# Layer-norm statistics spread over self-attention, and K's second part by a subtraction, in a two-layer cross-attention kernel

## Chip, cores, metric

One core of one Trainium2 chip. The metric is the device time of one execution in microseconds (us).

## The reference

Two cross-attention layers over 8 sequences of 56 tokens (x, 128 channels) and 8 contexts of 1500 rows (128 channels), 16 heads of 8 channels:

```python
q = _ln(latents, sa_ln_g, sa_ln_b)
x = latents + _mha(q, q, sa_in_w, sa_in_b, sa_out_w, sa_out_b)      # self-attention
qc = _ln(x, ca_q_ln_g, ca_q_ln_b)
kv = _ln(tokens, ca_kv_ln_g, ca_kv_ln_b)
x = x + _mha(qc, kv, ca_in_w, ca_in_b, ca_out_w, ca_out_b)          # cross-attention, layer 0
x = _fuse_moe(x, ...)         # norm, router, top 2 of 8 experts of 512, GELU
...
xn = layer_norm(x, ln_gamma, ln_beta)                               # layer 1
q = xn @ bit_quant(Wq).T + bq
k = context @ bit_quant(Wk).T + bk
v = context @ bit_quant(Wv).T + bv
scores = jnp.einsum('bqhd,bkhd->bhqk', q, k) * SCALE
x = residual + (softmax(scores) @ v @ bit_quant(Wo).T + bo)
# bit_quant: gamma = mean(|W|), weights rounded to -1, 0, 1 times gamma
```

## The kernel before

The work is written out by hand for each engine, in program order, with semaphores between engines. TensorE (PE) does products and transposes, ScalarE (ACT) evacuates PSUM and takes exponentials, VectorE (DVE) takes statistics, maxima and divisions, GpSimd (POOL) normalises context and makes parts of K, SyncE (SP) issues most DMAs.

A *unit* is one batch of one layer: u0, u1 and so on. A unit's context is normalised (12 chunks of 125 rows, in *thirds* of four), transposed (`transpose_ctx`, a third at a time into the bank MI), projected to K (`project_k`, thirds of 500 columns) and V (`project_v`). K is kept in fp32 (`kf`) and split into three bf16 parts (`ksplit`): the first is a rounded evacuation by ScalarE; POOL subtracts it from kf (`k_rest`, giving `kr`); VectorE casts that rest (`k_second_part`); POOL subtracts again (`k_third_part`). When all three exist SP copies them into `kst` (`restack`), whose rows serve as the operand of the scores.

The program has these stages on the way to the steady state:

1. Warming products (`keep_busy`: 128x256 products whose result nobody reads), token norm, q, k, v of self-attention.
2. Self-attention in SA_STEPS = 12 steps. In step i TensorE does in order: scores of batch i (while i < 8), the piece of SA_PIECES[i], transposes of batch i-1, the turn forth of batch i-4 (`on` to `attnT`), values of batch i-2, the second piece, the turn back of batch i-3 (`transpose_po`). VectorE in step i: maximum and subtraction of batch i, then `normalise` (the division) of batch i-3, K's second part of a third, then context work. POOL: `spread_q` makes the block-diagonal query mask of a batch (`qbd`), the rest is context and K work. The pieces are:

```python
SA_PIECES = {2: (("t", 0, 0), ("t", 0, 1)), 3: (("t", 0, 2),), 4: (("k", 0, 0),), 5: (("k", 0, 1),),
             6: (("k", 0, 2),), 7: (("t", 1, 0),), 8: (("t", 1, 1),), 9: (("t", 1, 2),)}
```

("t" a third's context transposes, "k" a third of K; then unit and third.) Today POOL normalises unit 1's context in its steps 4, 5 and 6, and VectorE normalises unit 0's.

3. Output projection of self-attention (four token tiles, each a bias product of one row and a product), K of unit 1, the second token norm, queries and their split in three bf16 parts, `load_qall` (six DMAs), `place_q`.
4. START_TILES = 18 maximum tiles of u0 (`max_tile` on TensorE, `reduce_tile` on VectorE), with V of u0 and the context of unit 2 between them; the row of maxima goes by DMA into the query operand (`shift`).
5. `run_windows(0)`: eight windows of 12 steps; a window does scores, exponentials and values of its unit, maximum tiles of the next, K of the one after. Then experts, then eight windows of layer 1.

The mean of |W| for the quantised layer is a sum on VectorE (`wabs`) and one product on TensorE (`gam`); today they stand before the first window, and the weights are made from window 4 on (TERNARY_AT).

Of the kernel before, what the change touches and what calls it, by code (L numbers as in the profile page):

```python
# [93 lines left out]
SPLIT2_AT = ((1, 11), (2, 0), (2, 1))  # L94
TERNARY_AT = ((4, 5), (4, 6), (4, 7), (4, 9), (4, 10), (4, 11), (5, 4), (5, 5), (5, 6), (5, 7), (5, 9))
# [82 lines left out]
def build_kernel(nc, x_in, ctx_in, ctxT_in, watt_in, vec_in, rows_in, rwT_in, w1T_in, w2T_in, b2_in,  # L178
                 ident_in, mask_in, out):
    with ExitStack() as ctx:  # L180
# [14 lines left out]
        MX_APART = MI[0:MROWS * 4, 0:L].bitcast(BF16)  # L195
        OT = ST[:, FORTH_STEP % 2, 1, 4 * PC:4 * PC + L]
# [292 lines left out]
        def _(pool):  # L489
# [46 lines left out]
            def k_third_part(n, i):  # L536
                pool.wait_ge(k2_done, n.count(3, i + 1))
# [43 lines left out]
            for i in range(SA_STEPS):  # L581
                if i == 0:
                    ctx_rstd(u0)
                if i + 2 < B:
                    spread_q(i + 2)
                if i == 3:
                    ctx_rstd(u1)
                if i == 8:
                    ctx_rstd(u0 + 2)
                if i in (4, 5, 6):  # L590
                    ctx_normalise(u1, (i - 4,))
                if i in (9, 10):
                    ctx_normalise(u0 + 2, (i - 9,))
# [4 lines left out]
                for kind, unit, third in SA_PIECES.get(i - 3, ()):  # L598
                    if kind == "k":
                        k_third_part(u0, third)  # L600
            token_rstd(1)
            ctx_normalise(u0 + 2, (2,))
            k_parts(u1, None)
# [9 lines left out]
        def _(act):  # L613
# [19 lines left out]
            def evac_k(n, i, bank=MI):  # L633
# [6 lines left out]
                wait(act, kr_done, n.count(3, i - 2))  # L640
                c = slice(THIRD * i, THIRD * (i + 1))
# [156 lines left out]
        def _(dve):  # L798
# [83 lines left out]
            def k_second_part(n, i):  # L882
                dve.wait_ge(kr_done, n.count(3, i + 1))
                c = slice(THIRD * i, THIRD * (i + 1))
                nc.vector.tensor_copy(ksplit[n.par][:, 1, c], kr[:, c]).then_inc(k2_done, 1)  # L885
# [33 lines left out]
            def normalise(back, full, rden_sem, done, full_at, rden_at, par):  # L919

                dve.wait_ge(full, full_at)
                heads = back[0:L, 0:H * VW].rearrange("q (h x) -> q h x", x=VW)
# [111 lines left out]
            def window(n):  # L1034
# [4 lines left out]
                for k in range(STEPS):  # L1039
# [57 lines left out]
            token_gain(0)  # L1097
            dve.wait_ge(ld_mask, 16)
            dve.wait_ge(sa_qp_full, 1)
            nc.vector.tensor_scalar(q_sa[:], MI[:, 0:N], bias_q(0), None, ALU.add).then_inc(sa_q, 1)  # L1100
            ctx_stats(u0, every)
            dve.wait_ge(cstat_ready, u0.count(1, 1))
            ctx_aggregate(u0)

            for i in range(SA_STEPS):
# [11 lines left out]
                if 0 <= i - 3 < B:  # L1117
                    normalise(SM[:, 1], sa_pot, sa_rden, sa_norm, i - 2, i - 2, (i - 3) % 2)
# [25 lines left out]
            split_q(0)  # L1144
            ctx_stats(u0 + 3, range(5, NCH))
            dve.wait_ge(cstat_ready, (u0 + 3).count(1, 1))
            ctx_aggregate(u0 + 3)
            nc.vector.tensor_reduce(wabs[:], watt[:, 2], AX.X, ALU.add, apply_absolute_value=True
                                    ).then_inc(wabs_ready, 1)
# [4 lines left out]
            for j in range(START_TILES):  # L1154
# [3 lines left out]
                if j in (1, 4, 7):  # L1158
                    k_second_part(first + 1, j // 3)
                if j == TILES // 2 - 1:  # L1160
                    max_parts(first, 0)
            dve.wait_ge(gam_full, 1)
            nc.vector.tensor_copy(gam[:], MI[:, 0:4]).then_inc(gam_ready, 1)
# [45 lines left out]
        def _(pe):  # L1209
# [27 lines left out]
            def project_out(n, done, prev=None):  # L1237
# [4 lines left out]
                for i, t in enumerate(OUT_PARTS[n]):  # L1242
                    tile = bank[0:TP, D * i:D * (i + 1)]
# [454 lines left out]
```

## Time and profile before

| | |
|---|---|
| median of 2 runs | 560.3 us (559.13 to 561.46) |
| profiled execution | 565.21 us, span 563.4 us, mean granted clock 0.956 |
| TensorE busy | 521.5 us (93%) |
| VectorE busy | 388.4 us (69%) |
| ScalarE busy | 334.4 us (59%) |
| GpSimd busy | 221.7 us (39%) |

The span is the time from the first to the last instruction of the profiled execution. Busy times are sums over the span. The granted clock is the share of the full TensorE clock that the chip allowed; 0.5 is the lower of its two levels (1.2 of 2.4 GHz).

### The profile page before, as it was taken

What the parts mean: (1) busy time and instruction counts of PE and PEld (TensorE: products, weight loads), DVE (VectorE), ACT (ScalarE), POOL (GpSimd) and SP (SyncE); (2) the same over time, 40 slices, a digit from 0 to 9 for tenths busy, and PEclk for the clock granted to TensorE, in tenths of its full rate; (3) what the DMA queues carried; (4) which work ended last, traced back from release to release, by engine and by line L of the source; (5) the groups of instructions that cost most, each with busy time, mean ns of one, the idle gap of its engine ahead of it and who ended that gap; (6) DMA issues with size and microseconds to landing.
All of it is one profiled execution on the core that took longest, in us unless ns stands there. A gap on an engine that the chain in (4) does not pass through costs nothing.

```text
span 563.4 us, 16349 instructions
## 1 busy us (share of the span) xinstructions
PE 521.5 (93%) x6692; PEld 391.6 (70%) x6692; DVE 388.4 (69%) x978; ACT 334.4 (59%) x527; POOL 221.7 (39%) x217
## 2 busy tenths in 40 slices
PE   7898857989999999999989999999999999999996
PEld 5786444667676767676767998867767676676775
DVE  4846687788887978878731535887877778686631
ACT  2356214567777676757676453476766767674473
POOL 5599823847685949405060200040414314040000
PEclk9899667899999999999999999999999999998798
DMA  5110727245555544363829301006475553735000
GB/s 161 51 57 22 189 62 158 84 96 143 120 143 116 141 119 125 87 178 88 223 53 239 116 2 31 2 1 161 108 179 111 149 143 88 188 85 128 1 10 9
DMA packets 37885, 58.69 MB, mean 104 GB/s; under 512 B 17972, under 2 KB 21420, under 8 KB 37812
## 3 DMA queue, kind: packets, MB, share of 16 engines
q1 hardware_dynamic: 37492, 57.60, 40.5%
q8 instruction: 53, 0.87, 0.6%
q14 instruction: 20, 0.16, 0.1%
q10 hardware_dynamic: 320, 0.06, 0.1%
HBM read 17.81 MB, written 0.23 MB: 32 GB/s over the span
## 4 chain that ended last, share of the span: by engine, by line
PE 71%; DVE 18%; DMA 4%; ACT 2%; SPq 2%; issue 2%; POOL 0%; DVEq 0%; ACTq 0%
PE PO L1398 15%; PE SM L1383 14%; DVE mxp L890 12%; PE ST L1355 11%; PE MI L1304 7%; PE ST L1586 4%; PE ST L1576 4%; PE MI L1294 3%; PE SM L1494 2%; DMA cxs<-in_ctx 2%; PE MI L1283 2%; PE MI L1330 2%; DMA xT<-in_ctxT 1%; ACT pts L678 1%; DVE cstat L862 1%
## 5 line engine op out<-in xcount | busy, mean ns | idle before, releaser
L890 DVE TENSOR_REDUCE mxp<-SM 112x1 f32<-112x500 f32 x374 | 240.5, 673 | 75.2 <-PE SM L1383 74.2
L678 ACT ACTIVATE pts<-ST 128x896 f32<-128x896 f32 x192 | 171.5, 913 | 33.0 <-PE ST L1355 32.6
L1383 PE MATMUL SM<-kst,qst 96*112 96x500 bf16 x374 | 144.7, 406 | 11.5 <-DVE mxp L890 9.2
L534 POOL TENSOR_TENSOR kr<-kf,ksplit 128x500 f32<-128x500 f32 x48 | 56.0, 1169 | 176.1 <-ACT ksplit L643 176.1
L1355 PEld LDWEIGHTS ST<-qst,kst 98*128 98x128 bf16 x1536 | 97.6, 101 | 28.1 <-issue 5.4
L1355 PE MATMUL ST<-qst,kst 98*128 98x112 bf16 x1536 | 109.0, 215 | 0.9 <-DMA qst<-mrow 0.9
L1398 PE MATMUL PO<-pts,vaug 125*32 125x112 f32 x3072 | 99.5, 267 | 2.2 <-ACT pts L678 1.9
L1383 PEld LDWEIGHTS SM<-kst,qst 96*112 96x112 bf16 x374 | 46.0, 130 | 61.2 <-DVE mxp L890 47.3
L1398 PEld LDWEIGHTS PO<-pts,vaug 125*32 125x32 f32 x3072 | 71.0, 111 | 14.9 <-ACT pts L678 5.3
L525 POOL TENSOR_SCALAR cxs<-cxs,cmv,crstd 125x128 f32<-125x128 f32 x84 | 67.1, 818 | 0.0
L539 POOL TENSOR_TENSOR ksplit<-kr,ksplit 128x500 bf16<-128x500 f32 x48 | 54.4, 1134 | 16.4 <-DVE ksplit L885 16.4
L655 ACT ACTIVATE vaug<-MI 125x512 f32<-125x512 f32 x48 | 28.7, 598 | 53.4 <-PE MI L1304 53.4
L642 ACT ACTIVATE kf<-MI,vec 128x500 f32<-128x500 f32 x46 | 31.2, 678 | 37.7 <-PE MI L1294 37.7
L1304 PEld LDWEIGHTS MI<-watt,xT 128*125 128x125 f32 x384 | 50.7, 193 | 3.1 <-ACT vaug L655 1.5
L1304 PE MATMUL MI<-watt,xT 128*125 128x128 f32 x384 | 51.8, 279 | 0.3 <-ACT vaug L655 0.3
L1294 PE MATMUL MI<-xT,watt 128*128 128x500 f32 x92 | 48.7, 611 | 1.1 <-ACT ksplit L643 0.8
L776 ACT ACTIVATE moe<-ST,vec 128x224 f32<-128x224 f32 x64 | 28.5, 448 | 34.6 <-PE ST L1576 33.5
L885 DVE CAST ksplit<-kr 128x500 bf16<-128x500 f32 x48 | 33.1, 690 | 10.1 <-POOL kr L534 10.1
L643 ACT ACTIVATE ksplit<-MI,vec 128x500 bf16<-128x500 f32 x46 | 30.8, 670 | 0.0
L518 POOL TENSOR_TENSOR crstd<-cvar,half_neg 125x12 f32<-125x12 f32 x8 | 18.3, 2288 | 21.7 <-DVE cvar L872 21.7
L630 ACT ACTIVATE xT<-MI,vec 128x500 f32<-128x500 f32 x24 | 18.4, 767 | 11.3 <-PE MI L1283 11.3
L513 POOL TENSOR_TENSOR xrstd<-xvar,half_neg 112x2 f32<-112x2 f32 (+1 forms) x6 | 4.9, 810 | 50.9 <-DVE xvar L816 50.9
(161 smaller groups left out, 543.8 us busy)
## 6 DMA issues: line engine op xcount, KB each, us to landing
kst<-ksplit SPq DMA_DIRECT2D x192, 187.5 KB, 3.6
cxs<-in_ctx SPq DMA_DIRECT2D x8, 750.0 KB
xT<-in_ctxT SPq DMA_DIRECT2D x8, 750.0 KB, 6.6
qst<-qall SPq DMA_DIRECT2D x56, 21.0 KB, 1.9
watt<-in_watt SPq DMA_DIRECT2D x1, 768.0 KB, 5.2
cxs<-in_w1T SPq DMA_DIRECT2D x3, 256.0 KB, 5.4
cxs<-in_w2T SPq DMA_DIRECT2D x3, 256.0 KB, 6.5
pts<-in_w1T SPq DMA_DIRECT2D x3, 256.0 KB, 5.0
```

The lines of the kernel that those rows point to most:

```text
L525: last = nc.gpsimd.tensor_scalar(cx[n.par][:, c], cx[n.par][:, c], cmv[n.par][:, c, 0:1], crstd[n.par][:, c:c + 1], ALU.subtract, ALU.mult)
L534: nc.gpsimd.tensor_tensor(kr[:, c], kf[:, c], ksplit[n.par][:, 0, c], ALU.subtract).then_inc(kr_done, 1)
L539: nc.gpsimd.tensor_tensor(ksplit[n.par][:, 2, c], kr[:, c], ksplit[n.par][:, 1, c], ALU.subtract).then_inc(k3_done, 1)
L642: nc.scalar.activation(kf[:, c], bank[:, 0:THIRD], ACT.Identity, bias=bias_k(n.s + 1)).then_inc(k_evac, 1)
L678: nc.scalar.activation(PT[:, k % PTB], ST[:, k % 2, :, 0:4 * PC], ACT.Exp, scale=SCALE).then_inc(exp_done, 1)
L885: nc.vector.tensor_copy(ksplit[n.par][:, 1, c], kr[:, c]).then_inc(k2_done, 1)
L890: nc.vector.tensor_reduce(mxp[:, j // 3, j % 3:j % 3 + 1], tile_bank(j, banks), AX.X, ALU.max).then_inc(sm_red, 1)
L1294: mm(bank[:, 0:THIRD], watt[:, n.s + 1, 1], xT[n.par][:, THIRD * i:THIRD * (i + 1)], start=True, stop=True).then_inc(kp_full, 1)
L1304: last = mm(MI[0:KC, D * c:D * (c + 1)], xT[n.par][:, at:at + KC], watt[:, n.s + 1, 2], start=True, stop=True)
L1355: last = mm(ST[:, k % 2, cc, PC * p:PC * (p + 1)], kst[n.par][:, 4 * half + p, at:at + 128], qst[n.par][:, 4 * half + p], start=True, stop ...
L1383: mm(tile_bank(j, banks), qst[n.par][0:SROWS, j // 3], kst[n.par][0:SROWS, j // 3, at:at + THIRD], start=True, stop=True).then_inc(sm_full, 1)
L1398: last = mm(PO[32 * p:32 * p + 32, PC * half:PC * (half + 1)], vaug[n.par][:, c, at:at + 32], PT[0:KC, k % PTB, cc, PC * p:PC * (p + 1)], ...
```

## The change

- Unit 0's statistics: six chunks before the self-attention loop instead of twelve; the other six and the aggregation in step 0.
- Unit 1's statistics in steps 2 and 3 (instead of 0 and 1), its aggregation in step 4 (instead of 2), its normalisation on VectorE in steps 6, 7, 8 (instead of POOL in steps 4, 5, 6). Unit 2's statistics in step 10 (instead of 6 and 7); its normalisation on POOL moves behind the loop.
- The two memsets of `vaug` move from behind the loop to the front.
- K's second part is `kf - ksplit0`, rounded by the write, instead of a cast of `kr`; it waits for the evacuation, not for POOL. ScalarE waits for it before it overwrites kf. Unit 1's second parts come right behind `split_q`, instead of between the start tiles.
- The last batches' turns: batch 6 turns back into the other bank (SA_BACK), the turns forth of the last batches come behind the turns back, the first third of unit 1's K is projected in step 10, and the output projection issues all bias products before its wait.
- The mean of the weights moves from the front of the first window to window 3 (sum in step 3, product and copy in step 8).
- Warming: 40 products at the start instead of 28, 10 more behind the token transposes, 3 in each of the steps 2 to 7 behind the wait for the subtraction, 6 instead of 8 in steps 0 and 1.

```diff
+WABS_AT, GAM_AT = (3, 3), (3, 8)
+        SA_BACK = [SM[:, 0] if b == B - 2 else SM[:, 1] for b in range(B)]
...
             for i in range(SA_STEPS):
+                if i + 2 < B:
+                    spread_q(i + 2)
                 if i == 0:
                     ctx_rstd(u0)
-                if i + 2 < B:
-                    spread_q(i + 2)
-                if i == 3:
+                if i == 4:
                     ctx_rstd(u1)
-                if i == 8:
-                    ctx_rstd(u0 + 2)
-                if i in (4, 5, 6):
-                    ctx_normalise(u1, (i - 4,))
-                if i in (9, 10):
-                    ctx_normalise(u0 + 2, (i - 9,))
...
+            ctx_rstd(u0 + 2)
             token_rstd(1)
-            ctx_normalise(u0 + 2, (2,))
-            k_parts(u1, None)
+            for i in range(3):
+                k_rest(u1, i)
+            ctx_normalise(u0 + 2, (0,))
+            for i in range(3):
+                k_third_part(u1, i)
+            ctx_normalise(u0 + 2, (1, 2))
...
             def k_second_part(n, i):
-                dve.wait_ge(kr_done, n.count(3, i + 1))
+                dve.wait_ge(k_evac, n.count(6, 2 * i + 2))
                 c = slice(THIRD * i, THIRD * (i + 1))
-                nc.vector.tensor_copy(ksplit[n.par][:, 1, c], kr[:, c]).then_inc(k2_done, 1)
+                nc.vector.tensor_tensor(ksplit[n.par][:, 1, c], kf[:, c], ksplit[n.par][:, 0, c], ALU.subtract
+                                        ).then_inc(k2_done, 1)
...
+                    if n.s == 0 and (n.c, k) == WABS_AT:
+                        nc.vector.tensor_reduce(wabs[:], watt[:, 2], AX.X, ALU.add, apply_absolute_value=True
+                                                ).then_inc(wabs_ready, 1)
+                    if n.s == 0 and (n.c, k) == GAM_AT:
+                        dve.wait_ge(gam_full, 1)
+                        nc.vector.tensor_copy(gam[:], MI[:, 0:4]).then_inc(gam_ready, 1)
...
+            nc.vector.memset(vaug[0][:], 1.0)
             dve.wait_ge(ld_mask, 16)
             dve.wait_ge(sa_qp_full, 1)
             nc.vector.tensor_scalar(q_sa[:], MI[:, 0:N], bias_q(0), None, ALU.add).then_inc(sa_q, 1)
-            ctx_stats(u0, every)
-            dve.wait_ge(cstat_ready, u0.count(1, 1))
-            ctx_aggregate(u0)
+            nc.vector.memset(vaug[1][:], 1.0).then_inc(v_ones, 1)
+            ctx_stats(u0, range(6))
...
                 if i == 0:
-                    ctx_stats(u1, range(5))
+                    ctx_stats(u0, range(6, NCH))
+                    dve.wait_ge(cstat_ready, u0.count(1, 1))
+                    ctx_aggregate(u0)
                 if i == 1:
                     ctx_normalise(u0, (0, 1))
-                    ctx_stats(u1, range(5, NCH))
                 if i == 2:
                     ctx_normalise(u0, (2,))
+                    ctx_stats(u1, range(4))
+                if i == 3:
+                    ctx_stats(u1, range(4, NCH))
+                if i == 4:
                     dve.wait_ge(cstat_ready, u1.count(1, 1))
                     ctx_aggregate(u1)
-                if i == 6:
+                if i in (6, 7, 8):
+                    ctx_normalise(u1, (i - 6,))
+                if i == 10:
                     ctx_stats(u0 + 2, every)
-                if i == 7:
                     dve.wait_ge(cstat_ready, (u0 + 2).count(1, 1))
                     ctx_aggregate(u0 + 2)
-            for buf in vaug:
-                last = nc.vector.memset(buf[:], 1.0)
-            last.then_inc(v_ones, 1)
...
                 for i, t in enumerate(OUT_PARTS[n]):
-                    tile = bank[0:TP, D * i:D * (i + 1)]
-                    mm(tile, ones_row[:], rows[0:1, D * layer:D * (layer + 1)], start=True, stop=False)
-                    if i == 0:
-                        pe.wait_ge(*done)
-                    last = mm(tile, attnT[:, TP * t:TP * (t + 1)], watt[:, layer, 3], start=False, stop=True)
+                    mm(bank[0:TP, D * i:D * (i + 1)], ones_row[:], rows[0:1, D * layer:D * (layer + 1)],
+                       start=(i == 0), stop=False, skip_group_check=True)
+                pe.wait_ge(*done)
+                for i, t in enumerate(OUT_PARTS[n]):
+                    last = mm(bank[0:TP, D * i:D * (i + 1)], attnT[:, TP * t:TP * (t + 1)], watt[:, layer, 3],
+                              start=False, stop=True, skip_group_check=True)
...
-            keep_busy(PO, 28)
+            keep_busy(PO, 40)
             pe.wait_ge(ld_x, 32)
             transpose_tokens(0)
+            keep_busy(PO, 10)
...
+                    wait(pe, sa_sub, i)
+                    if i >= 2:
+                        keep_busy(SM[:, 0], 3)
                     pe.wait_ge(sa_qbd, i + 1)
...
-                if 0 <= i - 4 < B:
-                    b = i - 4
-                    pe.wait_ge(sa_norm, b + 1)
...
+                if 0 <= i - 4 < B and i - 1 < B:
+                    sa_forth(i)
...
                     pe.wait_ge(sa_po, b + 1)
-                    wait(pe, sa_norm, b)
-                    transpose_po(SM[:, 1]).then_inc(sa_pot, 1)
+                    if b == B - 2:
+                        pe.wait_ge(sa_sub, B)
+                    else:
+                        wait(pe, sa_norm, b - 1 if b == B - 1 else b)
+                    transpose_po(SA_BACK[b]).then_inc(sa_pot, 1)
+                if i == SA_STEPS - 2:
+                    project_k(u1, 0, None, K_BANKS[0])
+                if i - 1 >= B:
+                    sa_forth(i)
```

## Rows read from the trace of the kernel before

**Rows 1.** The page's chain that ended last, by engine (share of the span).
```profile
PE 71%; DVE 18%; DMA 4%; ACT 2%; SPq 2%; issue 2%; POOL 0%; DVEq 0%; ACTq 0%
```

**Rows 2.** Busy time by stretch: us, engines, granted clock, DMA share, GB/s.
```profile
16.00:18.00 2.00, 0.10 (x1) 0.13 (x2) 1.69 (x9) 0.21 (x1) 1.35 (x1) 1.00 0.31 129
18.00:22.00 4.00, 4.00 (x26) 3.50 (x27) 2.83 (x8) 0.36 (x1) 4.00 (x3) 0.62 0.18 48
54.00:56.00 2.00, 0.81 (x10) 0.62 (x9) 0.99 (x4) 0.67 (x2) 2.00 (x3) 1.00 0.33 113
56.00:66.00 10.00, 9.87 (x23) 5.38 (x23) 6.26 (x16) 2.35 (x5) 7.79 (x11) 0.52 0.67 171
92.00:97.00 5.00, 5.00 (x23) 3.21 (x24) 1.94 (x3) 2.45 (x4) 0.14 (x1) 0.50 0.81 178
```

**Rows 3.** Timeline of the start: start, us, engine, line, what; and a memset.
```profile
13.01 2.42 DVE L862 BATCH_NORM_STATS2 cstat<-cxs 125x6 f32<-125x128 f32 x12 [2.00 <-DMA cxs<-in_ctx]
14.50 1.04 PE L1459 MATMUL SM<-steady 128*128 128x256 bf16 x8
16.48 0.62 DVE L1111 TENSOR_REDUCE nmx_sa<-SM 112x8 f32<-112x448 f32 x1
...
56.42 1.66 DVE L1137 MEMSET vaug<- 125x1920 f32 x1 [0.35 <-issue]
```

**Rows 4.** Chain of waits in a middle step: start, us, what.
```profile
30.80 1.71 PE SM L1494 x16
...
33.41 0.77 PE ST L1510 x8
...
35.43 1.71 PE SM L1494 x16
```

**Rows 5.** Chain of waits: a division, and the output projection.
```profile
44.71 0.26 DVE rden L923
...
44.99 0.28 DVE on L925
...
56.96 0.70 PE PO L1247 x2
...
61.88 0.70 DVE xt L937
```

**Rows 6.** Timeline of TensorE: the third piece of unit 1's context.
```profile
51.97 0.65 PE L1283 MATMUL MI<-ident,cxs 125*128 125x125 f32 x4
```

**Rows 7.** Timeline: a mask on POOL, context normalisations and a subtraction on VectorE.
```profile
18.88 3.34 POOL L504 TENSOR_TENSOR qbd<-qf,mask 128x896 f32<-128x896 f32 x2
...
21.40 2.71 DVE L878 TENSOR_SCALAR cxs<-cxs,cmv,crstd 125x128 f32<-125x128 f32 x8
...
26.57 1.11 DVE L878 TENSOR_SCALAR cxs<-cxs,cmv,crstd 125x128 f32<-125x128 f32 x4
...
70.81 0.63 DVE L850 TENSOR_TENSOR qr<-qf,qsplit 128x448 f32<-128x448 f32 x1
```

**Rows 8.** Durations by line, ns, minimum/median/maximum, first and last start.
```profile
L878 DVE TENSOR_SCALAR cxs<-cxs,cmv,crstd x12: 328/332/911, 21.4 to 27.3; 125x128 f32<-125x128 f32 x12
...
L539 POOL TENSOR_TENSOR ksplit<-kr,ksplit x48: 1124/1134/1144, 48.8 to 501.0; 128x500 bf16<-128x500 f32 x48
```

**Rows 9.** Chain of waits from the residual to the first window.
```profile
65.24 1.62 DVE xn L823 x4
...
76.41 0.47 DVE qst L914 x2
...
82.39 0.33 DVE ksplit L885
...
88.42 3.54 DMA qst<-mrow
```

**Rows 10.** Timeline: the sum of the weights; TensorE's wait in window 3.
```profile
74.94 0.68 DVE L1148 TENSOR_REDUCE wabs<-watt 128x4 f32<-128x512 f32 x1
...
197.16 0.65 PE L1283 MATMUL MI<-ident,cxs 125*128 125x125 f32 x4 [0.64 <-DVE on L925]
```

More of the change, by code:

```diff
@@ L536, in k_third_part @@
             def k_third_part(n, i):
+                pool.wait_ge(kr_done, n.count(3, i + 1))
                 pool.wait_ge(k2_done, n.count(3, i + 1))
@@ L640, in evac_k @@
                 wait(act, kr_done, n.count(3, i - 2))
+                wait(act, k2_done, n.count(3, i - 2))
                 c = slice(THIRD * i, THIRD * (i + 1))
@@ L921, in normalise @@
                 dve.wait_ge(full, full_at)
+                wait(dve, done, rden_at - 1)
                 heads = back[0:L, 0:H * VW].rearrange("q (h x) -> q h x", x=VW)
@@ L1117, in _ @@
                 if 0 <= i - 3 < B:
-                    normalise(SM[:, 1], sa_pot, sa_rden, sa_norm, i - 2, i - 2, (i - 3) % 2)
+                    normalise(SA_BACK[i - 3], sa_pot, sa_rden, sa_norm, i - 2, i - 2, (i - 3) % 2)
                 for kind, unit, third in SA_PIECES.get(i - 2, ()):
@@ L1144, in _ @@
             split_q(0)
+            for i in range(3):
+                k_second_part(u1, i)
             ctx_stats(u0 + 3, range(5, NCH))
@@ L1147, in _ @@
             ctx_aggregate(u0 + 3)
-            nc.vector.tensor_reduce(wabs[:], watt[:, 2], AX.X, ALU.add, apply_absolute_value=True
-                                    ).then_inc(wabs_ready, 1)
             first = u0
@@ L1157, in _ @@
                     place_q(first, 1)
-                if j in (1, 4, 7):
-                    k_second_part(first + 1, j // 3)
                 if j == TILES // 2 - 1:
                     max_parts(first, 0)
-            dve.wait_ge(gam_full, 1)
-            nc.vector.tensor_copy(gam[:], MI[:, 0:4]).then_inc(gam_ready, 1)
             run_windows(0, window)
@@ L1307, in project_v, with mean_weights @@
                 return v_evac, n.count(3, i + 1)
+            def mean_weights(prev):
+                misc_free(prev)
+                pe.wait_ge(wabs_ready, 1)
+                mm(MI[:, 0:4], mean_w[:], wabs[:], start=True, stop=True).then_inc(gam_full, 1)
+                return gam_ready, 1
             def project_k_apart(n, prev):
-                for i in range(3):
+                for i in range(1, 3):
                     last = project_k(n, i, prev, K_BANKS[i])
@@ L1425, in window @@
                         prev = project_v(nxt, k - V_STEP, prev)
+                    if n.s == 0 and (n.c, k) == GAM_AT:
+                        prev = mean_weights(prev)
                     if 0 <= k - CTX_STEP < 3 and ln_unit is not None:
@@ L1483, in piece, with sa_forth @@
                 return project_k(n, third, prev)
+            def sa_forth(i):
+                b = i - 4
+                pe.wait_ge(sa_norm, b + 1)
+                if i - 1 >= B:
+                    pe.wait_ge(sa_pt, min(i - 2, B))
+                    pe.wait_ge(sa_att, b - 1)
+                nc.tensor.transpose(ST[:, (i - 1) % 2, 1, 4 * PC:4 * PC + L],
+                                    on[:, b % 2].rearrange("q h d -> q (h d)"), ident[0:L, 0:L]
+                                    ).then_inc(sa_ont, 1)
             for i in range(SA_STEPS):
@@ L1491, in _ @@
                         pe.wait_ge(sa_k, 1)
-                    wait(pe, sa_sub, i)
                     for p in range(PAIRS):
@@ L1498, in _ @@
                     if i < 2:
-                        keep_busy(SM[:, 1], 8)
+                        keep_busy(SM[:, 1], 6)
                 if pieces:
@@ L1539, in _ @@
                     pe.wait_ge(sa_po, b + 1)
-                    wait(pe, sa_norm, b)
-                    transpose_po(SM[:, 1]).then_inc(sa_pot, 1)
+                    if b == B - 2:
[5 more added lines that the diff above has]
+                    project_k(u1, 0, None, K_BANKS[0])
+                if i - 1 >= B:
+                    sa_forth(i)
             pe.wait_ge(ld_rows, 48)
+            pe.wait_ge(sa_po, B)
             project_out(0, (sa_att, B))
@@ L1557, in _ @@
                     transpose_max(u0, 0)
-            misc_free(prev)
-            pe.wait_ge(wabs_ready, 1)
-            mm(MI[:, 0:4], mean_w[:], wabs[:], start=True, stop=True).then_inc(gam_full, 1)
-            prev = run_pass(0, (gam_ready, 1))
+            prev = run_pass(0, prev)
             last, v0 = Unit(0, None, B - 1), Unit(1, None, 0)
```

6 lines of the change are left out of this document (removed).

## The prediction

> **What bounds the kernel now.** I began with the chain of waits by engine [rows 1]: TensorE (PE) has most of it, VectorE (DVE) a good part, GpSimd (POOL) none. Work taken off POOL pays only where POOL holds up a DMA or another engine. Nearly every edit sits in the first 92 of 563.4 us; the steady windows are held by TensorE's own work. Then I read that stretch in order of time.
>
> 1. Start. The scores of batch 0 stand ahead of the warming products of 14.50, but the maximum over them begins at 16.48, because twelve statistics (2.42 us), which waited for the context until 13.01, and their aggregation run first [rows 3].
> 2. Steps 3 to 7. TensorE has no gap: a step takes 35.43 - 30.80 = 4.63 us: scores 1.71, a context piece or K third 0.90, and 2.02 for transposes, turn forth, values and turn back [rows 4]. VectorE waits for TensorE.
> 3. Tail. From the third piece of unit 1's context transposes, at 51.97 and without a wait [rows 6], to the end of the output projection at 61.88 [rows 5] it is 9.9 us. From 56 to 66 the granted clock is 0.52, the 1.2 GHz level, after 2 us in which TensorE was busy for 0.81. At 18 to 22 it was 0.62, after 0.10 of 2 us [rows 2].
> 4. From the residual to the first window: VectorE, the DMA of the query parts (queries placed at 76.41), maxima, and a DMA of 3.54 us with the row of maxima [rows 9].
>
> **The change, part by part.** I sum against the profiled execution (565.21 us, span 563.4). The runs' median is 560.3, 4.9 lower; I carry the difference over to it.
>
> *Start.* Six statistics instead of twelve precede the first maximum, and no aggregation: 13.01 + 1.2 = 14.2. The query masks come some 0.5 us later, because a memset of vaug (1.66 [rows 3]) moves ahead of the evacuation of q, where VectorE idled for about 1.2. So scores full at about 15.1, and the maximum 1.3 us earlier. The other statistics and the aggregation come behind it, so unit 0's context is normalised at about 21.2, hardly before the 21.40 of today [rows 7]. Following batches 1 to 3 through that queue gives the scores of batch 4 at 29.9 against 30.80 [rows 4]: **-0.9**. Putting the mask of batch 2 first on POOL costs nothing: it is ready near 17 and wanted at 20.
>
> *Three more warming products a step.* Back to back they take 0.11 us each (eight in 1.04, with the overlap of the first [rows 3]): 0.32. TensorE has no gap here, so batches 5, 6, 7 add **+1.0**. The scores of batch 7 start at 44.7 as now.
>
> *Unit 1's normalisation moves from POOL to VectorE.* This step decides. In step i VectorE now does maximum, subtraction, the division for batch i-3, K's second part, and only then a third of the context. The division waits for the turn back, TensorE's *last* operation of step i; the third is wanted by TensorE's *first* operation of steps 8 and 9, which have no scores. So TensorE stands still for this chain: division 0.26 + 0.28 [rows 5]; K's second part as a subtraction (0.63 for 448 columns [rows 7], so 0.70 for 500); four normalisations. These took 1.11 undisturbed [rows 7], together 2.4. But K's second part releases POOL's third part (1.13 [rows 8]) exactly then. With a two-input operation on POOL until 22.22, eight normalisations took 2.71 instead of 2.2 [rows 7], and the first of them, the longest, 0.91 against 0.33 [rows 8]. So four cost 1.1 to 2.1; I take 2.0, since the collision is built in: 3.3 us in step 8, 3.3 in step 9. In step 7 the scores cover part: turn back ends at 44.4, third ready at 47.7, wanted at 46.4: 1.3. Sum 7.9. Off that goes 0.7 that TensorE idles today in step 8: it begins at 44.7 + 1.71 + 0.4 + 2.0 = 48.8 and lasts to 51.97, 3.2 us for 2.5 of work. **+7.2**. Queued behind the waiting TensorE are the last transposes, values and turns, and ScalarE and VectorE wait for these.
>
> The Trainium skill (GPSIMD Engine Reference, Key points) says that GpSimd shares its SBUF interfaces with VectorE and contends with instructions in a 2-port mode or with two SBUF inputs. The rows at 21.40 agree. By that rule the subtraction contends in every window too, which the cast may have done already; that would change nothing where TensorE is the bound.
>
> *Clock.* Two standstills over 3 us exceed the idling of 1.2 in 2 us that preceded the fall at 56 [rows 2]. Of step 8's 2.5 us I take most at the lower level: **+2.0** (0 to 2.5).
>
> *Tail.* From the third piece on, at full clock: piece 0.45; values and two turns back with ScalarE's copy between them 2.8; K's first third 0.9; two turns forth 0.45; biases and products at half of today's 0.70 a pair [rows 5], 8 of them, 2.8: 7.4 us against 9.9. All at the low level 13.3. The biases leave the last wait, and K's first third fills a gap. I take 9.4, since the clock was low for 10 us today although TensorE was busy for 9.87 of them [rows 2]: **-0.5**. Output projection done at 61.88 + 8.8 = 70.6, and the row of additions starts there.
>
> *After it.* POOL's two-input subtractions follow the tokens' root directly, beside the token normalisation, which today takes 1.62 [rows 9]: +0.7 (0 to 1). VectorE gets three subtractions (2.1) before the queries are placed, loses the sum of the weights (0.68), and had 0.8 of slack from 75.62 to 76.41 [rows 9, 10]: **+0.7**. In the start tiles K's casts leave the chain, two at 0.33 [rows 9]: **-0.7**. Unit 1's K goes out earlier, so the DMA of 3.54 has less beside it [rows 9]: **-1.0** (0 to -1.5). The mean of the weights, in window 3, makes TensorE wait a step earlier for the division that its transposes wait for now (0.64 [rows 10]), plus its own products; it is hidden today in the wait for that DMA: **+0.4** (0 to 1). In the first window VectorE no longer waits for POOL before K's second part: **-0.9** (0 to -1.8). In later windows TensorE is the bound and this is worth nothing. The added waits on an engine's own or long finished work, SP's order and the regrouped biases of the later projections cost nothing: other TensorE work stands around them.
>
> Sum: +8.8 +0.7 +0.7 -0.7 -1.0 +0.4 -0.9 = **+8.0**. Profiled 573.2; median 560.3 + 8.0 = **568.3**.
>
> **Rivals.** (B) The standstills are short (2.4, 2.4, 0.4) and the clock holds: 5.2 - 0.7 = 4.5, tail -2.5, the rest -0.8: +1.2, **561.5**. For it: the four in 1.11 [rows 7]. Against: the 0.91 [rows 8] and both falls of the clock [rows 2].
> (C) As B, and the low clock of 92 to 97 [rows 2] goes too, because unit 1's K is there early and TensorE is denser: 2.5 less, **559.0**. Against: the wait for the DMA before 92 [rows 9] stays.
> (D) Slower: after the second standstill the clock does not come back before the output projection ends, as it did not between 56 and 66 [rows 2]. Tail 13.3 instead of 9.4: +12, **572.2**. It decides once the low level lasts over 10 us from 59 on.
> (E) The change does not do what it says: by an order that I misread VectorE has the thirds in time. Only the tail's gain and the rest are left, -2.5 - 0.8 = -3.3: **557.0**.
>
> **How the numbers follow.** Chances: forecast 0.48, B 0.20, C 0.10, D 0.15, E 0.07. The range takes in all but the outer part of D and E: 557.5 to 572.5. A measurement of this kernel tells about 2% (11.2 us): beyond 549.1 lies almost nothing (0.02), over 571.5 lies D (0.15), between them the rest (0.83).
>
> **What would show it.** In the changed profile: first maximum near 15.2; steps 4 to 7 of 4.95 us; TensorE idle about 3 us twice between 50 and 62, released by VectorE's context normalisation; the granted clock near 0.5 behind it; bias products ahead of the last turn's evacuation; queries placed 8 to 9 us after 76.41; windows as long as now. I am wrong if TensorE waits under 2 us at those two places, or if the low clock of 92 to 97 is gone.

## The result

The changed kernel takes 583.41 us in the median (578.92 to 584.39, 11 runs), the kernel before 563.57 (559.13 to 572.36, 10 runs): ratio 1.0345, 95% interval [1.0311, 1.0379]. That is 19.8 us slower in the medians (19.4 by the ratio), where 8.0 had been forecast. Runs over 1.5% above the fastest of their kernel (one of mask_wait, at 1647.95 us, and four of the ten of tail_only among them) are left out of every ratio, and of the medians in the section on the experiments. The profiled execution's span is 580.8 us against 563.4: 17.4 longer. Sums by place, below, are of the two profiles.

The chain of the page, as in [rows 1]:

```profile
PE 73%; DVE 19%; issue 3%; ACT 2%; POOL 1%; SPq 1%; DMA 0%; DVEq 0%; ACTq 0%; POOLq 0%
```

PE is up by 2 points, DMA down from 4 to 0. Such shares over 560 us say nearly nothing of a loss that arises in the first 92. The same point in the two executions, in order of time, shows where it went:

| point | before | forecast | after | measured |
|---|---|---|---|---|
| scores of batch 2 begin | 22.77 | earlier | 20.39 | -2.4 |
| scores of batch 3 begin | 26.80 | (none given) | 29.52 | +2.7 |
| scores of batch 4 begin | 30.73 | -0.9 | 37.30 | +6.6 |
| scores of batch 7 begin | 44.60 | +0.1 | 54.64 | +10.0 |
| third piece of unit 1's context | 51.97 | +9.3 | 71.38 | +19.4 |
| residual added | 61.88 | +8.8 | 82.67 | +20.8 |
| queries placed | 76.41 | +10.2 | 102.13 | +25.7 |
| scores of the first window | 92.00 | +8.5 | 116.01 | +24.0 |
| last maxima of layer 0's passes | 278.51 | +8.0 | 301.04 | +22.5 |
| last but one of the maxima | 529.16 | +8.0 | 546.82 | +17.7 |
| end of the span | 563.4 | +8.0 | 580.8 | +17.4 |

The stretches with the granted clock (columns as in [rows 2]):

```profile
22.00:25.00 3.00, 0.07 (x1) 0.00 (x0) 3.00 (x5) 0.00 (x0) 2.46 (x2) 1.00 0.01 3
26.00:42.00 16.00, 16.00 (x104) 12.93 (x103) 7.62 (x25) 5.52 (x9) 3.13 (x2) 0.50 0.13 49
...
66.00:84.00 18.00, 13.92 (x86) 9.69 (x86) 8.78 (x41) 4.53 (x10) 3.44 (x2) 0.50 0.54 128
```

TensorE stands still from 22 to 25, and then works without a gap at 1.2 GHz until 42. Before, 26 to 42 had the granted clock 1.00, with the same full TensorE. It is a cause that the forecast did not have at all. The timeline shows what made the gap:

```profile
21.12 3.34 POOL L506 TENSOR_TENSOR qbd<-qf,mask 128x896 f32<-128x896 f32 x2
21.21 4.87 DVE L881 TENSOR_SCALAR cxs<-cxs,cmv,crstd 125x128 f32<-125x128 f32 x8 [1.22 <-POOL crstd L520]
25.21 0.62 PE L1294 MATMUL MI<-ident,cxs 125*128 125x125 f32 x4 [3.13 <-DVE cxs L881]
```

VectorE's eight normalisations of unit 0 begin when they did before (21.21; 21.40 in [rows 7]) and take 4.87 us instead of 2.71, because now two masks stand beside them on POOL and not the tail of a row of two. TensorE waits 3.13 us for the first third. Two of the eight took nearly all of it, 1.70 and 1.72 us, about one mask each (durations in ns, minimum, median, maximum):

```profile
L881 DVE TENSOR_SCALAR cxs<-cxs,cmv,crstd x2: 1700/1708/1716, 21.2 to 22.8; 125x128 f32<-125x128 f32 x2
```

The standstills that were forecast are there as well:

```profile
54.90 0.66 DVE L888 TENSOR_TENSOR ksplit<-kf,ksplit 128x500 bf16<-128x500 f32 x1
55.49 2.00 DVE L881 TENSOR_SCALAR cxs<-cxs,cmv,crstd 125x128 f32<-125x128 f32 x4
55.71 1.19 POOL L542 TENSOR_TENSOR ksplit<-kr,ksplit 128x500 bf16<-128x500 f32 x1 [0.85 <-DVE ksplit L888]
...
57.63 0.62 PE L1294 MATMUL MI<-ident,cxs 125*128 125x125 f32 x4 [1.30 <-DVE cxs L881]
...
63.51 1.07 PE L1294 MATMUL MI<-ident,cxs 125*128 125x125 f32 x4 [3.24 <-DVE cxs L881]
...
71.38 1.07 PE L1294 MATMUL MI<-ident,cxs 125*128 125x125 f32 x4 [3.24 <-DVE cxs L881]
```

1.3, 3.24 and 3.24 us, within 0.1 us what the chain of division, K's second part and four normalisations of 2.0 had given. And behind the residual there is a third thing, one that had been priced too low:

```profile
85.94 3.31 POOL L536 TENSOR_TENSOR kr<-kf,ksplit 128x500 f32<-128x500 f32 x3
86.01 4.25 DVE L826 TENSOR_SCALAR xn<-xt,xmv,xrstd 112x128 f32<-112x128 f32 x4 [1.12 <-POOL xrstd L515]
...
90.32 1.01 PE L1233 MATMUL SM<-ident,xn 112*128 112x112 f32 x4 [5.32 <-DVE xn L826]
```

The token normalisation takes 4.25 us; beside a one-input operation it took 1.62 [rows 9]. The durations of single instructions tell how:

```profile
L881 DVE TENSOR_SCALAR cxs<-cxs,cmv,crstd x24: 328/332/1716, 21.2 to 70.9; 125x128 f32<-125x128 f32 x24
...
L826 DVE TENSOR_SCALAR xn<-xt,xmv,xrstd x16: 330/342/3320, 6.4 to 410.3; 112x128 f32<-112x128 f32 x16
```

One normalisation of 128 columns lasted 3.32 us, the length of POOL's whole row of three subtractions (3.31). Beside the two masks one normalisation did get through between them. In both cases VectorE had finished almost nothing when POOL's row ended: the collision costs about the length of the row.

### The profile page after: what moved, and what is told of

Read it like the earlier page. It is cut to its first block, busy times and chain, and to the rows that moved or that the text cites. A ratio compares the mean times of both kernels' runs of the same rounds, so it can differ in the third digit from the quotient of the medians.

```text
span 580.8 us, 16485 instructions
## 1 busy us (share of the span) xinstructions
PE 525.8 (91%) x6728; PEld 397.6 (68%) x6728; DVE 401.5 (69%) x990; ACT 333.9 (57%) x527; POOL 221.4 (38%) x205
## 4 chain that ended last, share of the span: by engine, by line
PE 73%; DVE 19%; issue 3%; ACT 2%; POOL 1%; SPq 1%; DMA 0%; DVEq 0%; ACTq 0%; POOLq 0%
PE PO L1416 14%; PE SM L1401 14%; DVE mxp L894 12%; PE ST L1373 10%; PE MI L1315 8%; PE ST L1618 4%; PE ST L1608 4%; PE MI L1305 3%; PE MI L1294 2%; PE SM L1528 2%; PE MI L1348 2%; PE ST L1544 1%; DVE cxs L881 1%; PE PO L1479 1%; ACT pts L681 1%
## 5 line engine op out<-in xcount | busy, mean ns | idle before, releaser
L1401 PE MATMUL SM<-kst,qst 96*112 96x500 bf16 x374 | 142.4, 399 | 12.5 <-DVE mxp L894 10.5
L536 POOL TENSOR_TENSOR kr<-kf,ksplit 128x500 f32<-128x500 f32 x48 | 57.5, 1200 | 175.0 <-ACT ksplit L646 175.0
L1373 PEld LDWEIGHTS ST<-qst,kst 98*128 98x128 bf16 x1536 | 96.0, 100 | 27.5 <-issue 4.4
L1373 PE MATMUL ST<-qst,kst 98*128 98x112 bf16 x1536 | 107.1, 213 | 1.0 <-DMA qst<-mrow 1.0
L1416 PE MATMUL PO<-pts,vaug 125*32 125x112 f32 x3072 | 97.4, 263 | 2.2 <-ACT pts L681 1.9
L1416 PEld LDWEIGHTS PO<-pts,vaug 125*32 125x32 f32 x3072 | 69.3, 109 | 14.6 <-ACT pts L681 5.3
L542 POOL TENSOR_TENSOR ksplit<-kr,ksplit 128x500 bf16<-128x500 f32 x48 | 62.0, 1304 | 18.9 <-DVE ksplit L888 18.9
L527 POOL TENSOR_SCALAR cxs<-cxs,cmv,crstd 125x128 f32<-125x128 f32 x72 | 57.5, 811 | 0.0
L888 DVE TENSOR_TENSOR ksplit<-kf,ksplit 128x500 bf16<-128x500 f32 x48 | 33.3, 698 | 4.6 <-ACT ksplit L646 4.6
L1294 PE MATMUL MI<-ident,cxs 125*128 125x125 f32 x96 | 16.9, 305 | 13.1 <-DVE cxs L881 10.9
```

Of the source, the lines that this page charges most:

```text
L527: last = nc.gpsimd.tensor_scalar(cx[n.par][:, c], cx[n.par][:, c], cmv[n.par][:, c, 0:1], crstd[n.par][:, c:c + 1], ALU.subtract, ALU.mult)
L536: nc.gpsimd.tensor_tensor(kr[:, c], kf[:, c], ksplit[n.par][:, 0, c], ALU.subtract).then_inc(kr_done, 1)
L888: nc.vector.tensor_tensor(ksplit[n.par][:, 1, c], kf[:, c], ksplit[n.par][:, 0, c], ALU.subtract).then_inc(k2_done, 1)
L1373: last = mm(ST[:, k % 2, cc, PC * p:PC * (p + 1)], kst[n.par][:, 4 * half + p, at:at + 128], qst[n.par][:, 4 * half + p], start=True, stop ...
L1401: mm(tile_bank(j, banks), qst[n.par][0:SROWS, j // 3], kst[n.par][0:SROWS, j // 3, at:at + THIRD], start=True, stop=True).then_inc(sm_full, 1)
L1416: last = mm(PO[32 * p:32 * p + 32, PC * half:PC * (half + 1)], vaug[n.par][:, c, at:at + 32], PT[0:KC, k % PTB, cc, PC * p:PC * (p + 1)], ...
```

## The experiments

Eleven kernels. Each ratio is against the kernel before, on the same chip. The first four each take one suspect out of the changed kernel. One execution can start later than another with the same code: batch 2's scores begin at 22.77, 23.38, 24.28 and 24.56 in four profiles (the kernel before, tail_only, sub_only, u1_dve) whose kernels are the same up to there. So the time between two points of one profile says more than either point; a table at the end of this section has it.

**Masks behind the normalisation.** One wait on POOL, no work less:

```diff
+                if i == 1:
+                    pool.wait_ge(cn_ready, u0.count(3, 2))
                 if i + 2 < B:
                     spread_q(i + 2)
```

> The changed kernel, in which POOL makes the masks of batches 3 and 4 only after VectorE has normalised the first two thirds of unit 0's context (one more wait on POOL, no work less). Theory (collision with POOL's two-input masks): the eight normalisations take 2.3 us instead of 4.87, TensorE's wait of 3.13 us at 22 to 25 shrinks under 1 us, the granted clock does not fall at 26 and stays at 1.00 to 42; scores of batch 7 start near 45 to 46 instead of 54.8, and the execution is 8 to 10 us shorter than the changed kernel's 583, about 574. Rival 1 (the normalisations are slow by themselves when the statistics come late): still above 4 us and no gain. Rival 2 (the clock falls there whatever the wait): the wait shrinks, but only 2 to 3 us are gained, 581.

Measured: 573.50 us (three runs, 573.14 to 578.22), ratio 1.0209 [1.0152, 1.0267]: 9.9 under the changed kernel in the medians, 7.7 by the ratios, 9.5 in the profiled spans. Timeline and stretches:

```profile
21.40 2.14 DVE L883 TENSOR_SCALAR cxs<-cxs,cmv,crstd 125x128 f32<-125x128 f32 x8 [1.22 <-POOL crstd L520]
24.65 2.90 DVE L883 TENSOR_SCALAR cxs<-cxs,cmv,crstd 125x128 f32<-125x128 f32 x4
```

```profile
26.00:42.00 16.00, 15.45 (x176) 12.83 (x176) 10.14 (x41) 8.61 (x17) 9.74 (x7) 1.00 0.14 50
```

2.14 us instead of 4.87, TensorE's longest wait for a third there 0.6 instead of 3.13, the clock 1.00 instead of 0.50, and in the same 16 us 176 products instead of 104. Batch 7's scores begin at 45.0 instead of 54.6. The collision is shown, and that the low clock hangs on this gap. The masks now meet the last third (2.90 for four), which hurts less. Both rivals fall. The 9.6 us of that point are still there at the end of the span (9.5).

**Third part behind the normalisation.**

```diff
                     if kind == "k":
+                        pool.wait_ge(cn_ready, u1.count(3, third + 1))
                         k_third_part(u0, third)
```

> The changed kernel, in which POOL makes K's third part of unit 0 only after VectorE has normalised the third of unit 1's context that follows K's second part. Theory: each group of four normalisations takes 1.1 us instead of 1.98, so TensorE's three waits become 0.4, 2.4 and 2.4 instead of 1.3, 3.2 and 3.2; 2.5 to 3 us less in all, 580.5, with the clock as low as before behind them. Rival (no collision, the chain itself is that long): waits of 3.2 remain and the time stays at 583.

Measured: 582.03, ratio 1.0334 [1.0294, 1.0374]. Four normalisations take 1.10 each time, and the waits are 5.1 us in all, the longest 2.4, as the theory said; but the time falls only by 1.4 in the medians, and the ratio's interval overlaps with the changed kernel's. In its profile the 2.6 us do come through at their place: from batch 7's scores to the residual it takes 25.38 instead of 28.03. Batch 7 itself begins 1.4 later there, before anything that this edit touches. So 0.9 us of each long standstill is the collision, the other 2.4 are the order alone; the runs cannot tell a gain of 2.6 from none.

**K's rests behind the token normalisation.**

```diff
+            pool.wait_ge(xn_ready, 2)
             for i in range(3):
                 k_rest(u1, i)
```

> The changed kernel, in which POOL subtracts unit 1's K rests only after VectorE has normalised the tokens (one more wait on POOL). Theory: the four token normalisations take 1.1 us instead of 4.25, and 3 us are gained in full since they are on the chain: 580. Rival: K's parts of unit 1 are then late (by 3 us) and the first window waits for them, so that the gain is given back there: 583.

Measured: 578.18, ratio 1.0253 [1.0201, 1.0305], 5.2 less in the medians (its profile had a span of 579.1, 1.7 less). In that profile:

```profile
L827 DVE TENSOR_SCALAR xn<-xt,xmv,xrstd x16: 330/341/346, 6.7 to 408.6; 112x128 f32<-112x128 f32 x16
```

No token normalisation over 0.35 us is left, the four take 1.11. From the residual to the placed queries it takes 16.14 instead of 19.46 us, 3.3 less, as expected; the late K of unit 1 does not give it back. The two other figures are both off for reasons outside the edit. The profile's batch 7 begins 1.5 later than in the changed kernel's profile, so its span shows 1.7. And the runs of both kernels fall into two groups with different mean clocks: 578.92 and 579.19 (0.951) and the rest from 582.5 to 584.4 (0.939 to 0.945) for the changed kernel; 575.84 and 576.22 (0.951), 580.14 and 580.93 (0.945) here. Group against group the gain is 3 us; half of the four runs here lie in the lower group, and two of the twelve of the changed kernel.

**Unit 1's context on POOL again.** Steps 4 to 6 on POOL, as before; all else changed.

```diff
-                if i in (6, 7, 8):
-                    ctx_normalise(u1, (i - 6,))      # VectorE
...
+                if i in (4, 5, 6):
+                    ctx_normalise(u1, (i - 4,))      # POOL
```

> The changed kernel with unit 1's context normalised on POOL in steps 4, 5 and 6 as before, nothing else undone. Theory (the standstills behind the division decide the tail): TensorE's waits of 3.2 us in steps 8 and 9 go, the clock stays up behind them, and 9 to 12 us are gained: 572 to 574. The first fall of the clock at 26 stays. Rival 1 (the low clock of the tail follows from the first fall, not from these waits): only about 7 us gained, 576. Rival 2 (POOL is then as full as before, late with unit 1's context and K): under 4 us gained.

Measured: 569.89, ratio 1.0103 [1.0061, 1.0145]: 13.5 less in the medians, 14.2 in the spans, more than the 9 to 12 expected. Of TensorE's waits between 40 and 70 only one of 0.8 for ScalarE's copy is left. The granted clock is 1.00 from batch 7's scores (51.55) to the residual (65.84), in spite of the first fall. In mask_wait, with the standstills and without the first fall, it is 0.50 from 54 to 74, with the residual at 73.04. So the tail's low clock follows from the standstills, not from the first fall. Both rivals fall.

Not all of the 14.2 us is the edit's. After the same gap (3.14 us) and with the same work for TensorE up to there, the clock was back at 36 in this profile, in the changed kernel's at 43, in third_wait's at 45:

```profile
26.00:35.00 9.00, 9.00 (x60) 7.85 (x58) 4.38 (x13) 3.92 (x6) 1.69 (x1) 0.50 0.04 5
36.00:42.00 6.00, 6.00 (x76) 4.86 (x68) 3.63 (x14) 3.54 (x8) 1.69 (x1) 1.00 0.28 118
```

So batch 7 begins 3.1 earlier, before the edit acts. Without that, 11.1 of the spans' 14.2 are left, which is inside the 9 to 12.

**All three out.** Masks, rests and unit 1 on POOL together.

> The changed kernel with three of the causes taken out together: masks behind unit 0's normalisation, unit 1's context on POOL again, K's rests of unit 1 behind the token normalisation. Theory (the three account for the loss): by their single gains of 7.5, 13.5 and about 3 us it should come to 559 to 561, equal to the kernel before (563). Rival (the first fall of the clock and the later one overlap, so that the gains don't add; or the tail changes and warming products cost by themselves): 566 or more.

Measured: 560.82, ratio 0.9973 [0.9935, 1.0012], its median between the expected ends and no different from before. What the three leave of the change neither gains nor costs anything that can be told here. The single gains in the spans are 9.5 + 14.2 + 1.7 = 25.4, together 24.5; in the medians the three sum to 28.6 and give 22.6 together. With runs of one kernel 4 us apart no more can be said than that they add roughly and account for the loss.

Then the other direction: single parts of the change in the kernel before.

**Only unit 1's normalisation on VectorE.** K's second part is still the cast of `kr`; unit 2's statistics move to steps 9 and 10, its normalisation on POOL behind the loop.

```diff
-                if i in (4, 5, 6):
-                    ctx_normalise(u1, (i - 4,))      # POOL
...
+                if i in (6, 7, 8):
+                    ctx_normalise(u1, (i - 6,))      # VectorE
```

> The kernel before with only unit 1's normalisation moved to VectorE, steps 6 to 8 (unit 2's statistics then in steps 9 and 10, its normalisation on POOL behind the loop). K's second part is still a cast of POOL's rest. Theory: the same chain (division, second part, four normalisations beside POOL's third part) makes TensorE wait about 3 us at the second and the third piece, with low clock behind: 8 to 12 us over the kernel before, 571 to 575. Rival (the loss needs the subtraction or the other edits): within 3 us of 563.

Measured: 579.98, ratio 1.0314 [1.0229, 1.0398]: this one part alone costs nearly as much as the whole change. The groups of four take 2.00, 1.98 and 1.98, TensorE waits 7.3 us in three pieces. The stretches:

```profile
42.00:56.00 14.00, 10.55 (x102) 8.41 (x100) 7.46 (x17) 6.18 (x13) 4.23 (x4) 0.72 0.01 1
56.00:66.00 10.00, 6.19 (x50) 4.78 (x54) 3.44 (x10) 2.68 (x5) 1.32 (x2) 0.50 0.00 0
```

The clock falls in the middle of the standstills and stays low. The loss was expected at 8 to 12 and is 17. The residual is added at 76.99 instead of 61.88 (+15.1), of which 1.5 were there at batch 7, before the edit acts, and 13.6 arise behind it; the queries are placed at 93.55 (+17.1). In the changed kernel the same stretch is 2.8 us shorter (28.03 for 30.85); which of its other edits does that was not tried, beyond the 1.6 of the tail's order below. The rival, that the subtraction is needed, falls.

**Only the tail.** Bank of batch 6, turns forth behind turns back, K's first third in step 10, biases first.

> The kernel before with only the last batches' turns, K's first third of unit 1 in step 10 and biases first. Theory: bias products leave the last wait and the gap is filled, 2 to 3 us earlier output projection: 560.5. Rival: the output projection runs at the low clock whatever its order, the time is that of the kernel before, 563, or a little over, since K's third takes 1.8 us at the low clock on the chain.

Measured: 560.66 against 562.48 for the kernel before on that chip, ratio 0.9973 [0.9926, 1.0020]. That is near the 560.5 expected, but not clear of no difference. Its timeline:

```profile
55.40 0.60 PE L1333 MATMUL SM<-ident,po 128*56 128x36 f32 x8 [0.84 <-ACT po L762]
55.94 1.10 PE L1297 MATMUL ST<-xT,watt 128*128 128x500 f32 x2
56.97 0.33 PE L1495 MATMUL ST<-ident,on 56*128 56x56 f32 x2
57.23 1.68 PE L1245 MATMUL PO<-rows,ones_row 1*112 1x128 f32 x8
58.84 2.05 PE L1249 MATMUL PO<-watt,attnT 128*112 128x128 f32 x8
```

The residual is added at 60.93, 1.0 earlier than before, although the third piece of context comes 0.6 later: the tail itself gains 1.6 us, not the 2.5 that full clock would give. None of it is left where the queries are placed (76.56 for 76.41): VectorE waits there 1.42 us, instead of 0.79, for the DMA of the query parts.

**Only the subtraction.**

> The kernel before with only K's second part by subtraction (and its waits). Theory: windows are held by TensorE, so within 1 us of 563; the row of K's second part shows 0.66 us each instead of 0.41 to 1.37. Rival (a subtraction from two SBUF inputs meets POOL in every window): 3 us or more slower. Second rival (VectorE freed from POOL's rest): 2 us faster in the first window.

Measured: 565.17 against 562.48, ratio 1.0047 [1.0012, 1.0082]: 0.5% slower, just clear of no change. The durations of K's second part and who waited:

```profile
L887 DVE TENSOR_TENSOR ksplit<-kf,ksplit x48: 660/669/1202, 46.5 to 502.3; 128x500 bf16<-128x500 f32 x48
its engine sat idle before it (us, times) until:
  ACT ksplit L645: 4.6, 3
```

The minimum is 0.66 instead of 0.40, the idling before it 4.6 instead of 10.1 us. A steady window takes 25.9 us, 0.1 less than before, so the steady windows neither gain nor lose, and the median of 0.67 shows no meeting with POOL in most of them: the first rival's mechanism is not seen. The first maxima of unit 0 come 2.1 later (89.28 for 87.17), but 1.3 of it was there at batch 7, before the first subtraction; the three subtractions among the start tiles explain the other 0.8 (0.25 each). Unit 1's first maxima come 3.8 later (117.95 for 114.11), so the first window loses 1.8 more. Why it does stays open; TensorE's granted clock is 0.50 there from 108 to 112.

Last, three variants of the kernel with all three out.

**VectorE, but one step earlier.** As with all three out, but unit 1's normalisation on VectorE in steps 5, 6, 7.

```diff
-                if i in (6, 7, 8):
-                    ctx_normalise(u1, (i - 6,))
+                if i in (5, 6, 7):
+                    ctx_normalise(u1, (i - 5,))
```

> The changed kernel with the masks and the K rests waiting as in the run with all causes out, but unit 1's normalisation stays on VectorE, one step earlier: steps 5, 6, 7. Theory (not the engine but the place behind the division decides): TensorE finds each third ready, no wait over 0.7 us at the pieces, no low clock before 56; 560 to 563. Rival (VectorE has no room for it: maximum and subtraction of the next batch then come late, and the steps of 4.9 us grow): one step longer by 1 to 3 us each, 566 to 570.

Measured: 560.54, ratio 0.9933 [0.9898, 0.9968]. The groups of four take 2.76, 2.00 and 1.99, as long or longer than in the changed kernel, and nobody waits: TensorE's only waits from 40 to 64 are 0.8 and 0.4 us, and the steps stay at 4.87. Against the changed kernel it is 23 us, but that holds the two added waits too. The pair that has only the step between batch 7 and the residual is mask_wait and this run: same engine, same work, same collision, the same wait of the masks; 28.02 us there and 17.40 here, so 10.6 us for one step. It is also the only version here that beats the kernel before beyond its interval, by 0.7%; but it is one of eleven kernels, and its interval overlaps with that of all_fixes.

**No warming products in steps 2 to 7.**

> The kernel with the three causes out, without the three warming products of steps 2 to 7. Theory (they are added in full where TensorE has no gap): a step falls from 4.87 to 4.6 us, 1.3 to 1.6 us less, 559. Rival (they hold the clock in the thin steps 2 and 3): a fall of the granted clock between 18 and 30, 2 to 5 us slower, 563 to 566.

Measured: 561.79, ratio 0.9995 [0.9963, 1.0026]. Batch 7's scores begin 1.0 earlier (44.04 for 45.05), so the products are added in full, and the clock holds between 18 and 42 without them. The rest goes back later: TensorE now waits 2.0 us for POOL's last third of unit 1, the clock falls there (0.75 from 50 to 54, where all_fixes has 1.00), and the residual is added at 64.38 instead of 61.53. Neither expectation is borne out as a sum.

**Second parts of unit 1 between the start tiles.**

> The kernel with the three causes out, with unit 1's second parts of K back between the start tiles. Theory: queries are placed 1.5 us earlier (the DMA of the query parts becomes the bound), and the start tiles take 1.3 to 2.0 us more (0.66 each): no change, 560 to 562. Rival: unit 1's K is later by 8 us and its copies go beside the DMA with the maxima again, which then takes over 3 us: 563.

Measured: 562.62, ratio 0.9989 [0.9957, 1.0020]. Queries are placed 2.0 earlier (75.77 for 77.81) and the maxima are there 0.8 earlier (87.30 for 88.12): no difference in sum.

The stretch that decides, from the beginning of batch 7's scores to the addition of the residual, side by side:

| kernel | batch 7 | residual | between |
|---|---|---|---|
| before | 44.60 | 61.88 | 17.28 |
| changed | 54.64 | 82.67 | 28.03 |
| mask_wait | 45.02 | 73.04 | 28.02 |
| third_wait | 56.04 | 81.42 | 25.38 |
| rest_wait | 56.09 | 84.07 | 27.98 |
| u1_pool | 51.55 | 65.84 | 14.29 |
| all_fixes | 45.05 | 61.53 | 16.48 |
| u1_dve | 46.14 | 76.99 | 30.85 |
| tail_only | 45.27 | 60.93 | 15.66 |
| sub_only | 45.85 | 63.16 | 17.31 |
| early | 45.59 | 62.99 | 17.40 |
| all_fixes_no_warm | 44.04 | 64.38 | 20.34 |
| k_late | 45.04 | 61.67 | 16.63 |

Every kernel with the normalisation on VectorE in steps 6 to 8 needs 25 to 31 us for it, every other one 14 to 20.

## Why the prediction was wrong in size

The direction, the place and the mechanism of the largest term were right. The sum was 8.0 in place of 17.4 in the profile and 19.8 in the medians. What had been said of single marks came in: the first maximum began at 15.21 (about 15.2 forecast), a step took 4.87 us (4.95), TensorE waited over 3 us twice. What failed was the start: a collision of VectorE with POOL's masks was put at nothing.

- **Start: forecast -0.9 with +1.0 for warming; measured +10.0 at batch 7.** This is the step that failed. It said that unit 0's context "is normalised at about 21.2, hardly before the 21.40 of today", which is true of its beginning (21.21), and counted no change in its length. Of POOL it followed the mask of batch 2 only ("costs nothing"). The two masks that stand behind the root of unit 0's statistics on POOL came later with it (21.12 for 18.88), since six statistics had moved behind the first maximum; so they ran beside the normalisation until 24.46. The part on unit 1 used just this collision ([rows 7, 8]). With 4.87 us and the gap of 3.13 the clock fell, and some 17 us of gapless TensorE work ran at half speed; mask_wait shows both.
- **Unit 1's normalisation: forecast +7.2 and +2.0 for the clock; measured 19.4 - 10.0 = +9.4.** Right, and the waits too (7.9 forecast, 7.8 measured); u1_pool, third_wait and early show its parts.
- **Tail: forecast -0.5; measured 20.8 - 19.4 = +1.4.** The clock was low throughout, against the 9.4 us assumed it took 11.3. So the term was mis-sized by 1.9. tail_only puts the tail's own gain at 1.6.
- **From the residual to the queries: forecast +1.4; measured +4.9.** The bound of 0 to 1 for the token normalisation was wrong, and the forecast gave no working for it: POOL's row of three subtractions makes it 4.25 instead of 1.62, +2.6; rest_wait shows it. Of the other 2.3, half lies in the transposes and products behind it, which ran at the low clock (1.83 us for the two products instead of 0.99), and half in VectorE's work before the queries, where the three subtractions, again beside POOL, took 2.78 instead of the 2.1 forecast.
- **Queries to first scores: forecast -1.7; measured -1.7.** The DMA with the maxima landed 2.1 us after its issue instead of 3.6: 1.5 less, the far end of what had been said; the start tiles gave 0.2 of their 0.7.
- **First windows: forecast -0.9 and +0.4 for the mean; measured -1.5 in sum** up to the end of layer 0's passes. The window with the mean took 26.9 us instead of 25.9, so the mean cost 1.0 and not 0.4, and the other windows gave more.
- **Behind layer 0's passes: nothing forecast; measured 17.4 - 22.5 = -5.1.** Of it 3.8 arise at once, near the end, where the kernel before has a fall of the clock in this profile (last section). It is an accident of the profile that was summed against, and without it the miss would be larger.

Of the two signs of being wrong one did not come (TensorE waited 3.24 us, not under 2) and one did: the low clock of 92 to 97 is gone at the same place of the program (116 to 121 has 1.00), without making up for the rest.

The rival D named what then happened in the tail, that the clock does not come back before the projection ends, but at 12 us it fell short of the result, since it knew of one fall and not of two.

The Trainium skill's rule on the shared interfaces (GPSIMD Engine Reference, Key points) was named, and then used for one place only. It is about VectorE's instruction: one in a 2-port mode or with two SBUF inputs contends. The profile does not name the mode of the normalisations, but they behave as the rule has it, with 3.32 us for one beside POOL's subtractions and 0.33 alone. Of the subtraction with two SBUF inputs the prediction said that by the rule it contends in every window; of 48 in sub_only the median is 0.67 us and the minimum 0.66, so in most windows it met nothing.

Open: what decides when the clock comes back after the same gap; how the loss of u1_dve divides between waits and clock, since it alone costs nearly as much as the whole change; and the first window of sub_only. The single gains add up within 1 us in the spans and 6 in the medians, since each execution meets the clock in its own way.

## What to carry to other kernels

When work moves to another engine, ask at which place in that engine's order it stands and what the instruction in front of it waits for: the same normalisation one step earlier is free, and behind a wait for the other engine's last operation it cost 10.6 us here, 13.6 in the kernel before (17 in its whole run). Price a collision of VectorE and GpSimd by the whole uninterrupted row on GpSimd, and look for it at every place where the change shifts either, not only where it is first noticed. A gap of 3 us on TensorE is to be charged with the slow stretch behind it, which here lasted 10 to 20 us.

## What was not expected of the hardware

- A one-input SBUF operation of VectorE, 0.33 us alone, took up to 3.32 us beside three two-input operations in a row on POOL (3.31 us), so it did not get in between them; beside two masks (3.34 us) two took 1.70 and 1.72, so there one did; beside POOL's one-input normalisation four of them took 1.62 instead of 1.11.
- Fully busy TensorE from 26 to 42 us stayed at the lower clock level for all of it. After the same gap and with the same work the low level lasted 10 us in u1_pool's profile and 20 in those of third_wait and rest_wait. In the kernel before, after the thin stretch from 16 to 18, it was back within 4 us (0.62 from 18 to 22, 0.95 from 22 to 26). What decides this was not tried. It made 3 us and more between two executions whose work was the same. Whether the two groups of runs (rest_wait) come from it is open, since no trace is of a run of the lower group.
- In the last windows the same thin stretch (TensorE busy 1.44 and 1.47 in two stretches of 2 us) is followed by a fall in the kernel before and not in all others. From the third last to the second last of the maxima (VectorE's reduce to `nmx`) it takes 14.05 us before, 14.21 in u1_dve, 11.79 in tail_only, and 10.28 in the changed kernel, mask_wait, rest_wait, third_wait and sub_only; early has 14.13. It alone makes 3.8 us of the difference between the two profiles that were compared. It does not explain the two groups of runs of the changed kernel: the profile of that kernel lacks this fall and belongs to the upper group. The stretch in the kernel before:

```profile
516.00:518.00 2.00, 1.47 (x6) 0.51 (x5) 2.00 (x4) 1.05 (x2) 0.00 (x0) 0.82 0.95 210
518.00:520.00 2.00, 2.00 (x33) 1.80 (x35) 0.77 (x2) 0.92 (x1) 0.00 (x0) 0.50 0.93 205
```
